# Two norms before the experts: where the second factor is multiplied in, and which engine applies the first

## The chip, the cores and the metric

One core of one Trainium2 chip. The metric is device time in microseconds (us) for one execution. Three executions of the kernel before gave 2112.01 us at the median (2111.83 to 2112.74).

## The reference

A graph layer and then a mixture-of-experts layer over 6250 nodes with 256 features. Only the second is touched by the change, together with the addition between the two. Cut to what matters:

```
x = x + gnn(layernorm(x))                      # 4 heads; the sums are divided by a denominator per head
n1 = (x - mean(x)) / sqrt(var(x) + 1e-5)       # outer norm; the router reads this
logits = n1 @ Wr + br
top 2 of 8 experts, their two softmax weights renormalised to sum 1
n2 = (n1 - mean(n1)) / sqrt(var(n1) + 1e-5)    # inner norm; the experts read this
y_e = gelu((n2 * g_e + b_e) @ W1_e + b1_e) @ W2_e + b2_e
x = x + sum over the 2 chosen experts of weight * y_e
```

As `n1` has mean 0 in each row, `n2` is `n1` times one number per row, 1 / sqrt(var(n1) + 1e-5). The kernels compute that number from `var(x)` alone.

## The kernel before, in words

Nodes stand in NT = 49 tiles of 128 rows (one row in each partition). Five stages follow each other, with all engines meeting between two stages: nodes and plan, the edge sums (`aggregate`), routing (`route`), the slot table (`slot_table`), and the experts (`experts`). Inside a stage each engine runs its own list of instructions in the order in which the code writes it, and semaphores alone tie the lists together. No scheduler moves anything, so the order of the code on each engine is the order of the work.

**Routing** goes over seven chunks of seven tiles. VectorE divides the sums of a chunk by the denominators (L1227, four instructions, one for each head). GpSimd adds them to x (L1212). VectorE takes the statistics (L1232 to L1250). ScalarE takes two square roots (L1341, L1342), the outer norm's factor `rstd` and the inner norm's factor `rin`. VectorE applies the outer norm tile by tile (L1260, into `xt`). TensorE transposes each tile (L1376). ScalarE copies the transposed tile out (L1349, `rxT`) and then multiplies the untransposed one by `rin` (L1350, `xnorm`), which SyncE stores to `xnd` in HBM. After the seven tiles TensorE forms the logits, transposed (L1383), ScalarE copies them out (L1355), TensorE turns them back (L1391), ScalarE copies again (L1358), and only then does TensorE begin the next chunk. After the last chunk VectorE picks the two experts of each node for all 49 tiles together (from L1284), TensorE counts the nodes of each expert (L1396, L1397), and VectorE computes each node's slot and, at the end, the expert of each slot tile (`erow`, L1329 to L1332).

**The slot table** turns node-to-slot into slot-to-node (`token`, `dest`), bound by small matmuls. In this stage the experts' weights are loaded, too.

**Experts** has ETL = 56 tiles of 256 slots, two halves of 128 (T = 2) each. A row of `xnd` is 256 features and two weights (XW = 258 numbers). The order on each engine for tile n is:

- GpSimd: gather the rows of tile n+3 into one of four buffers (L1623, two indirect DMAs), then add the finished tile n to the output (L1612, two indirect DMAs, which wait until ScalarE has weighed both halves of y). In the list this reads: add(n-1), gather(n+3), add(n), gather(n+4).
- TensorE: first layer of tile n+1 (L1648), transposes of tile n+2 (L1637, wait for the gather's semaphore `x_in`), second layer of tile n (L1659).
- ScalarE: gelu of tile n+1 (L1701, eight instructions), then the weighing of y of tile n (L1713, two instructions).
- VectorE: splits h of tile n+1 into two 16-bit parts (L1748, L1750) in halves, with the affine map of tile n+2 between the halves (L1730 to L1742), then takes y of tile n out of PSUM (L1778).

The waits that tie these together, in the words of the code:

```python
pool.wait_ge(y_gated, T * (n + 1))      # GpSimd, ahead of add(n)
pe.wait_ge(x_in[(s + 2) % R], ...)      # TensorE, ahead of the transposes of tile n+2
act.wait_ge(y_out, T * n + 2 + T)       # ScalarE, ahead of the weighing of tile n
```

## Time and profile before

The profiled execution took 2113.99 us, of which 2112.2 us are the span of the trace that all rows count in.

| what | value |
|---|---|
| time, median of 3 | 2112.01 us |
| profiled execution, its span | 2113.99 us, 2112.2 us |
| TensorE matmul busy | 1510.0 us (71%) |
| VectorE busy | 1340.3 us (63%) |
| GpSimd busy | 1321.3 us (63%) |
| ScalarE busy | 1042.0 us (49%) |
| chain that ended last: hps L1648, yps L1659 | 14%, 14% of the span |

Busy shares are averages over five stages with different limits. In the trace the routing stage lies between 1297 and 1416 us, the slot table between 1416 and 1467 us, and the experts from there to the end. DVE is VectorE, ACT is ScalarE, POOL is GpSimd, SP is SyncE, PE is TensorE's matmuls.

### The profile page before, as it was taken

The numbers are of one execution on the slowest core, as the hardware profiler recorded it, in microseconds if no ns is written. First come the engines' busy times: TensorE is split into PE (matmuls) and PEld (weight loads), VectorE is DVE, ScalarE is ACT, GpSimd is POOL, SyncE is SP. The second block draws the span as 40 slices with busy tenths as digits, with TensorE's granted clock in tenths as the row PEclk, the third lists the DMA queues.
The fourth block names the chain that finished last, engine by engine and source line by source line (L and its number), as shares of the span: only waits on it lengthen the run. The fifth ranks groups of instructions, "written<-read, shape, count | busy, mean of one in ns | idle before, by whom it ended". The sixth has DMA issues, their size and how long they took to land. (4 is left out here: it accounts for less than half of the span.)

```text
span 2112.2 us, 38581 instructions
## 1 busy us (share of the span) xinstructions
PE 1510.0 (71%) x8406; PEld 1110.0 (53%) x8407; DVE 1340.3 (63%) x3350; ACT 1042.0 (49%) x3606; POOL 1321.3 (63%) x1207
## 2 busy tenths in 40 slices
PE   6810256666766677676666564847999999999998
PEld 6600133443434344344334342215888888888887
DVE  7612556766766676676666678854666666666665
ACT  1500267677667767757556644531333333333333
POOL 4776777777777777777777742301455556555555
PEclk9955577767767776777777776765999999999999
DMA  6412456556555655644444421538122232222231
GB/s 231 147 41 74 149 164 170 151 159 172 160 154 165 175 151 159 172 113 111 110 114 110 110 72 36 171 47 351 30 47 45 45 49 46 45 44 46 46 48 24
DMA packets 144258, 235.15 MB, mean 111 GB/s; under 512 B 36177, under 2 KB 105049, under 8 KB 141722
## 3 DMA queue, kind: packets, MB, share of 16 engines
q0 software_dynamic: 65248, 143.26, 28.7%
q1 hardware_dynamic: 78906, 90.95, 12.9%
q14 instruction: 93, 0.76, 0.1%
q8 instruction: 11, 0.18, 0.0%
HBM read 179.62 MB, written 56.35 MB: 112 GB/s over the span
## 5 line engine op out<-in xcount | busy, mean ns | idle before, releaser
L990 POOL DMA_INDIRECT z<-zt,srcV x832 | 801.3, 963 | 263.9 <-issue 179.5
L1083 PE MATMUL ups<-z,hot 128*128 128x260 f32 x1664 | 631.6, 532 | 205.5 <-ACT z L1008 157.5
L1008 ACT ACTIVATE z<-z 128x64 f32<-128x64 f32 x2496 | 606.6, 332 | 5.3 <-ACT z L1020 4.8
L1083 PEld LDWEIGHTS ups<-z,hot 128*128 128x128 f32 x1664 | 397.0, 260 | 401.4 <-DVE acc L887 227.5
L887 DVE TENSOR_TENSOR acc<-ups,acc 128x260 f32 x832 | 349.6, 420 | 240.3 <-PE ups L1083 221.8
L1612 POOL DMA_INDIRECT out_dram<-y,dest x112 | 232.7, 2078 | 243.1 <-ACT y L1713 218.2
L1648 PE MATMUL hps<-exT,w 128*128 128x256 f16 x2736 | 310.3, 274 | 6.8 <-issue 5.5
L1659 PE MATMUL yps<-w,hparts 128*128 x2688 | 302.6, 273 | 0.0
L1648 PEld LDWEIGHTS hps<-exT,w 128*128 x2736 | 267.1, 98 | 43.2 <-issue 11.0
L1659 PEld LDWEIGHTS yps<-w,hparts 128*128 128x128 f16 x2688 | 262.8, 98 | 30.0
L1701 ACT ACTIVATE h<-hps,b1T 128x256 f32<-128x256 f32 x456 | 185.1, 472 | 61.7 <-PE hps L1648 45.9
L1713 ACT ACTIVATE y<-y,slot_gate 128x256 f32<-128x256 f32 x112 | 50.8, 500 | 325.7 <-DVE y L1778 325.7
L1748 DVE CAST hparts<-h 128x1024 f16<-128x1024 f32 x114 | 82.9, 727 | 165.5 <-ACT h L1701 165.5
L1623 POOL DMA_INDIRECT xs<-xnd,token x116 | 131.5, 1134 | 84.5 <-POOLq L1406 49.5
L1013 ACT ACTIVATE factor<-now_max 1x256 f32<-1x256 f32 x26 | 10.8, 414 | 288.0 <-DVE now_max L852 288.0
L862 DVE TENSOR_TENSOR hot<-row_ps,dstV 128x512 f32<-128x512 f32 x208 | 142.9, 687 | 12.1 <-issue 5.4
L1750 DVE TENSOR_TENSOR hparts<-h,hparts 128x1024 f16<-128x1024 f32 x114 | 139.7, 1225 | 3.9
L1053 PE MATMUL col_ps<-ident,es_cols 128*128 128x128 f32 x26 | 12.0, 463 | 118.2 <-DVE es_cols L791 118.2
L892 DVE TENSOR_TENSOR z<-z,ex_ps 128x256 f32<-128x256 f32 x208 | 84.9, 408 | 0.0
L1778 DVE SCALAR_TENSOR_TENSOR y<-yps,b2b 128x256 f32<-128x256 f32 x112 | 42.3, 419 | 52.5 <-PE yps L1659 52.5
L523 POOL DMA_INDIRECT numberI<-ids,tile_ix x50 | 51.8, 1035 | 36.7 <-DMA ids<-srcI 21.8
L1053 PEld LDWEIGHTS col_ps<-ident,es_cols 128*128 128x128 f32 x26 | 4.7, 179 | 130.7 <-DVE es_cols L791 103.0
(323 smaller groups left out, 1510.2 us busy)
## 6 DMA issues: line engine op xcount, KB each, us to landing
wraw<-in_L_ffn_W_dram SPq DMA_DIRECT2D x64, 256.0 KB, 4.1
wsplit<-wparts SPq DMA_DIRECT2D x64, 256.0 KB, 3.2
w<-wsplit SPq DMA_DIRECT2D x16, 1024.0 KB, 22.0
z<-zt,srcV POOLq DMA_INDIRECT x832
xnd<-xnorm SPq DMA_DIRECT2D x7, 896.0 KB, 4.9
x<-in_x_dram SPq DMA_DIRECT2D x6, 896.0 KB, 10.0
out_dram<-x SPq DMA_DIRECT2D x6, 896.0 KB
zt<-zsb SPq DMA_DIRECT2D x7, 520.0 KB, 3.2
```

The source lines that it names most:

```text
L862: dve.tensor_tensor(hot[:, b, :, :], iota.unsqueeze(1).to_broadcast([P, HB, P]), K["dstV"][:, bass.ds(g * GV + HB * k, HB)].unsqueeze(2).t ...
L887: dve.tensor_tensor(rows, ups[j % NB][:, 0:ZW], rows, ALU.add).then_inc(added, 1)
L892: dve.tensor_tensor(part, part, ex.unsqueeze(2).to_broadcast([P, HEADS, FH]), ALU.mult).then_inc(v_scaled, 1)
L990: pool.indirect_dma_start(out=z[:, g % 2, j, :], out_offset=None, in_=zt[:, :], in_offset=bass.IndirectOffsetOnAxis(ap=K["srcV"][:, n:n + ...
L1008: ins = act.activation(part, part, ACT.Copy, scale=z[:, h, j, D + hd:D + hd + 1])
L1083: pe.matmul(ups[j % NB][:, 0:ZW], hot[:, (j // HB) % 2, j % HB, :], z[:, h, j, :], start=True, stop=True).then_inc(multiplied, 1)
L1612: pool.indirect_dma_start(out=out[:, :], out_offset=bass.IndirectOffsetOnAxis(ap=K["dest"][:, T * n + t:T * n + t + 1], axis=0), in_=y[:, ...
L1623: pool.indirect_dma_start(out=xs[:, n % R, t, :], out_offset=None, in_=xnd[:, :], in_offset=bass.IndirectOffsetOnAxis(ap=K["token"][:, of: ...
L1648: mm = pe.matmul(out, w1[:, bass.ds(e, 1), wp, k, m * P:(m + 1) * P].rearrange("p a h -> p (a h)"), xT[:, s % B, xp, k, :], start=(q == 0) ...
L1659: mm = pe.matmul(yps[t][:, 0:D], hp[:, hpart, s % B, m, t * P:(t + 1) * P], w2[:, bass.ds(e, 1), wp, m, :].rearrange("p a d -> p (a d)"), ...
L1701: act.activation(h[:, m, :], hps[m // 2][:, (m % 2) * EP:(m % 2 + 1) * EP], ACT.Gelu, bias=b1T[:, bass.ds(e, 1), m], scale=1.0 / SC).then_ ...
L1750: dve.tensor_tensor(hp[:, 1, s % B, ms, :], h[:, ms, :], hp[:, 0, s % B, ms, :], ALU.subtract).then_inc(h_split, 1)
```

## The change: what it does, and the diff

1. **The addition of the sums** moves from GpSimd to VectorE (`add_sums`), one instruction for each chunk.
2. **The outer norm** moves from VectorE to ScalarE, as one activation with a scale and a bias per row. VectorE computes the bias (`shifts`). ScalarE's list interleaves the norm of tile t with the copy of the transposed tile t-1. The copy by `rin` is gone, SyncE stores `xt` itself, and `xt` and `rxT` have two buffers of a chunk each.
3. **TensorE in routing** puts the logits of chunk c-1 behind the second transposed tile of chunk c, and their turning back behind the sixth. The logits stay in PSUM; VectorE adds the bias from there.
4. **Choosing and counting** is done in two parts (four chunks, then three), the scan over tiles is one instruction over the chosen flags instead of eight over the counts, and `erow` is computed in the slot table's stage, behind VectorE's last one-hot instruction.
5. **The inner factor** is stored with the row (`gate[:, :, 2]`, XW = 259). In the experts' stage ScalarE multiplies it into the gathered rows in place (`norm`, two instructions for each tile), and TensorE's transposes wait for that.

```diff
-XW = D + 2
+XW = D + 3
@@ route, GpSimd
-            with pool.Fori(0, NT // C) as c:
-                tiles = bass.ds(c * C, C)
-                pool.wait_ge(divided, c * HEADS + HEADS)
-                pool.tensor_tensor(X[:, tiles, :], X[:, tiles, :], K["acc"][:, tiles, 0:D], ALU.add).then_inc(x2_ready, 1)
@@ route, VectorE
+            def add_sums(c):
+                tiles = slice(c * C, (c + 1) * C)
+                dve.wait_ge(divided, (c + 1) * HEADS)
+                dve.tensor_tensor(X[:, tiles, :], X[:, tiles, :], K["acc"][:, tiles, 0:D], ALU.add).then_inc(x2_ready, 1)
...
+            def shifts(c):
+                at = slice(c * C, (c + 1) * C)
+                dve.wait_ge(root, 2 * c + 1)
+                dve.scalar_tensor_tensor(out=shift[:, at], in0=mv[:, at, 0], scalar=-1.0, in1=rstd[:, at],
+                                         op0=ALU.mult, op1=ALU.mult).then_inc(shifted, 1)
             divide(0)
             for c in range(NT // C):
+                add_sums(c)
+                moments(c)
                 if c + 1 < NT // C:
                     divide(c + 1)
-                statistics(c)
-                moments(c)
-                if c:
-                    apply(c - 1)
-            apply(NT // C - 1)
+                shifts(c)
...
+            for part, (c0, c1) in enumerate(PARTS):
...
+                dve.wait_ge(lg_ready, c1)
...
+            after(dve.tensor_tensor_scan(flat[0], flat[1], flat[2], 0.0, ALU.mult, ALU.add))
...
-            for e in range(NE):
-                after(dve.tensor_tensor_scan(upto[:, :, e], total[:, :, e], zero[:, :], 0.0, ALU.add, ALU.add))
@@ route, ScalarE
+            for c in range(NT // C):
+                roots(c)
+                act.wait_ge(shifted, c + 1)
+                if c >= 2:
+                    act.wait_ge(xn_out[c % 2], c // 2 * 16)
                 for j in range(C):
-                    act.wait_ge(turned, c * C + j + 1)
-                    act.activation(xT[:, j, :], tps[j % 2][:, 0:D], ACT.Copy).then_inc(xT_ready, 1)
-                    act.activation(xnorm[:, j, :], xt[:, j, :], ACT.Copy, scale=rin[:, bass.ds(c * C + j, 1)]).then_inc(xn_made, 1)
+                    t = c * C + j
+                    act.activation(xt[:, c % 2, j, :], X[:, t, :], ACT.Identity, bias=shift[:, t:t + 1], scale=rstd[:, t:t + 1]).then_inc(xt_ready, 1)
+                    if t:
+                        keep(t - 1)
+                    if c and j == 3:
+                        keep_logits(c - 1)
@@ experts, TensorE
-            pe.wait_ge(x_in[0], 16 * T)
+            pe.wait_ge(normed, T)
...
-                    pe.wait_ge(x_in[(s + 2) % R], (16 * T) * i + 16 * T * ((s + 2) // R + 1))
+                    pe.wait_ge(normed, n * T + 3 * T)
                     turn(s + 2)
@@ experts, ScalarE
+            def norm(s, round_):
+
+                act.wait_ge(x_in[s % R], round_ * (16 * T))
+                for t in range(T):
+                    act.activation(xs[:, s % R, t, 0:D], xs[:, s % R, t, 0:D], ACT.Copy, scale=xs[:, s % R, t, D + 2:XW]).then_inc(normed, 1)
+
+            for s in range(R - 1):
+                norm(s, 1)
...
-            with act.Fori(0, ETL // B) as i:
-                for s in range(B):
-                    n = i * B + s
+            with act.Fori(0, ETL // R) as i:
+                for s in range(R):
+                    n = i * R + s
                     e = expert_of(n + 1)

                     act.wait_ge(h_split, 4 * n + 4)
                     gelu(n + 1, e)
+                    norm(s + R - 1, i + (s + R - 1) // R + 1)
                     weigh(n, s)
```

Two places show what the engines' lists become. First ScalarE in the experts' stage, from the last gelu instruction of a tile to the end of the weighing. Before (`y_out` and `gate_made` are what the weighing waits for):

```order
L1701 ACTIVATE h<-hps,b1T 128x256
L1710 ISA
L1713 ISA [waits gate_made,y_out]
L1713 ACTIVATE y<-y,slot_gate 128x256
L1713 ISA
L1713 ACTIVATE y<-y,slot_gate 128x256
```

And of the changed kernel (`slots_in0` is the semaphore of the gather of tile n+3):

```order
L1726 ACTIVATE h<-hps,b1T 128x256
L1734 ISA
L1736 ACTIVATE xs<-xs 128x256 [waits slots_in0]
L1736 ACTIVATE xs<-xs 128x256
L1743 ISA
L1746 ISA [waits gate_made,y_out]
L1746 ACTIVATE y<-y,slot_gate 128x256
L1746 ISA
L1746 ACTIVATE y<-y,slot_gate 128x256
```

The two multiplications of tile n+3 stand between the gelu of tile n+1 and the weighing of tile n, and the first of them waits for a gather. GpSimd's list keeps its order around that gather.

Second TensorE in the routing stage, from the sixth tile of a chunk to the logits. Before (a loop over chunks; `rtps` holds a transposed tile, `ltps` the transposed logits, `lps` the logits turned back):

```order
L1376 MATMUL rtps0<-ident,xt 128x128 [waits rxT_ready,xt_ready]
L1376 MATMUL rtps0<-ident,xt 128x128
L1383 MATMUL ltps0<-rxT,wr 8x512 [waits rxT_ready]
L1383 MATMUL ltps0<-rxT,wr 8x512
L1383 MATMUL ltps1<-rxT,wr 8x384 [waits rxT_ready]
L1383 MATMUL ltps1<-rxT,wr 8x384
```

And of the changed kernel, from the second tile of chunk 1 on:

```order
L1400 MATMUL rtps0<-ident,xt 128x128 [waits rxT_ready,xt_ready]
L1400 MATMUL rtps0<-ident,xt 128x128
L1381 MATMUL ltps0<-rxT,wr 8x512 [waits rxT_ready]
L1381 MATMUL ltps0<-rxT,wr 8x512
L1381 MATMUL ltps1<-rxT,wr 8x384 [waits rxT_ready]
L1381 MATMUL ltps1<-rxT,wr 8x384
L1400 MATMUL rtps1<-ident,xt 128x128 [waits rxT_ready,xt_ready]
L1400 MATMUL rtps1<-ident,xt 128x128
```

The logits of a chunk now stand between the second and the third tile of the next one, so the third tile's transposes are queued behind them.

## Rows read from the trace of the kernel before

**Rows 1.** The page: the chain that ended last, by line.

```profile
PE hps L1648 14%; PE yps L1659 14%; PE etps L1637 1%; DMA xs<-xnd,token 0%; POOLq L1546 0%; POOL out_dram L1612 0%; POOL xs L1623 0%; DVE exT L1740 0%; DVE xe L1735 0%; ACTq L1546 0%; DVEq L1546 0%; DVE exT L1738 0%; ACT h L1701 0%; ACTq L1705 0%; ACTq L1715 0%
```

**Rows 2.** Stretches (columns named in the first row): slot table, experts.

```profile
core 0: us, PE busy (x) PEld busy (x) DVE busy (x) ACT busy (x) POOL busy (x), PEclk, DMA share, GB/s
...
1416.00:1467.00 51.00, 40.66 (x196) 27.66 (x196) 27.83 (x44) 11.22 (x7) 1.36 (x3) 0.50 0.98 330
1499.00:2103.00 604.00, 601.13 (x5489) 537.54 (x5486) 378.89 (x658) 228.13 (x550) 353.41 (x218) 1.00 0.28 45
```

**Rows 3.** Timeline (start, duration, engine, what, idle before): routing, first chunks.

```profile
1298.99 8.13 DVE L1227 TENSOR_TENSOR acc<-acc,rden 128x448 f32<-128x448 f32 x8
1301.54 4.04 POOL L1212 TENSOR_TENSOR x<-x,acc  x1 [4.08 <-DVE acc L1227]
...
1312.17 2.18 DVE L1227 TENSOR_TENSOR acc<-acc,rden 128x448 f32<-128x448 f32 x4
...
1319.42 2.30 DVE L1260 TENSOR_SCALAR xt<-x,rmv,rrstd 128x256 f32<-128x256 f32 x7
...
1350.33 2.22 DVE L1227 TENSOR_TENSOR acc<-acc,rden 128x448 f32<-128x448 f32 x4
```

**Rows 4.** Timeline: routing, the last two chunks.

```profile
1376.30 4.87 PE L1383 MATMUL ltps<-rxT,wr 128*8 128x512 f32 x8
...
1377.68 2.35 DVE L1260 TENSOR_SCALAR xt<-x,rmv,rrstd 128x256 f32<-128x256 f32 x7 [7.89 <-ACT rrstd L1341]
...
1382.98 0.38 ACT L1349 ACTIVATE rxT<-rtps 128x256 f32<-128x256 f32 x1 [0.33 <-PE rtps L1376]
...
1383.66 0.37 ACT L1349 ACTIVATE rxT<-rtps 128x256 f32<-128x256 f32 x1
```

**Rows 5.** Timeline: VectorE from the first choosing instruction to the stage's end.

```profile
1392.97 0.57 DVE L1284 TENSOR_TENSOR lg<-lg,brb 128x392 f32<-128x392 f32 x1 [12.88 <-issue]
...
1400.77 0.23 DVE L1299 TENSOR_SCALAR both<-both,tri 128x8 f32<-128x8 f32 x1
...
1404.81 2.34 DVE L1311 TENSOR_TENSOR_SCAN upto<-total,rzero 128x49 f32<-128x49 f32 x8
...
1415.54 0.21 DVE L1332 TENSOR_SCALAR erow<-trow 1x128 int32<-1x128 f32 x1
```

**Rows 6.** Timeline: VectorE in the slot table, behind its last one-hot instruction.

```profile
1462.94 0.27 DVE L1499 COPY found<-scps 128x112 f32<-128x112 f32 x1 [8.32 <-PE scps L1535]
```

**Rows 7.** Timeline: experts, one tile from weighing to weighing.

```profile
1763.21 0.91 ACT L1713 ACTIVATE y<-y,slot_gate 128x256 f32<-128x256 f32 x2 [5.82 <-DVE y L1778]
...
1764.94 1.69 POOL L1612 DMA_INDIRECT out_dram<-y,dest  x1 [4.00 <-ACT y L1713]
...
1766.93 2.33 POOL L1612 DMA_INDIRECT out_dram<-y,dest  x1 [0.30 <-issue]
...
1770.89 1.02 POOL L1623 DMA_INDIRECT xs<-xnd,token  x1 [0.30 <-issue]
...
1774.13 0.91 ACT L1713 ACTIVATE y<-y,slot_gate 128x256 f32<-128x256 f32 x2 [5.82 <-DVE y L1778]
```

**Rows 8.** The gathers' tile `xs`, 1769 to 1772 us: time from issue to landing.

```profile
DMA to landing us min/median/max: 2.8/2.8/2.8
```

**Rows 9.** Timeline: experts, a tile whose GpSimd issues take longest.

```profile
1597.89 0.91 ACT L1713 ACTIVATE y<-y,slot_gate 128x256 f32<-128x256 f32 x2 [5.82 <-DVE y L1778]
...
1606.22 1.58 POOL L1623 DMA_INDIRECT xs<-xnd,token  x1 [0.30 <-issue]
```

**Rows 10.** Timeline: the last weighing and the adds behind it.

```profile
2104.36 0.91 ACT L1713 ACTIVATE y<-y,slot_gate 128x256 f32<-128x256 f32 x2 [5.82 <-DVE y L1778]
2106.05 1.57 POOL L1612 DMA_INDIRECT out_dram<-y,dest  x1 [6.55 <-ACT y L1713]
```

**Rows 11.** Timeline: experts, TensorE's first two first layers.

```profile
1477.82 7.59 PE L1648 MATMUL hps<-exT,w 128*128 128x256 f16 x48 [2.66 <-issue]
...
1486.65 5.41 PE L1648 MATMUL hps<-exT,w 128*128 128x256 f16 x48 [1.25 <-ACT h L1701]
```

More of the change, by code:

```diff
@@ L1200, in _ @@
             sp.wait_ge(x2_out, 16 * (NT // C + 2))
-            sp.wait_ge(xn_out, 16 * (NT // C))
+            for b in range(2):
+                sp.wait_ge(xn_out[b], 16 * ((NT // C + 1 - b) // 2))
         @block.gpsimd
@@ new lines, in moments @@
+                dve.wait_ge(ln_step, ln.n)
+                for t in range(c * C, (c + 1) * C):
+                    dve.bn_aggr(mv[:, t, :], stats[:, t, :]).then_inc(ln_step, ln.one())
+                dve.wait_ge(ln_step, ln.n)
+                by_norm(dve.tensor_scalar(vinv[:, at], mv[:, at, 1], EPS, None, ALU.add))
+                by_norm(dve.reciprocal(vinv[:, at], vinv[:, at]))
+                by_norm(dve.tensor_tensor(inner[:, at], mv[:, at, 1], vinv[:, at], ALU.mult))
+                by_norm(dve.tensor_scalar(inner[:, at], inner[:, at], EPS, None, ALU.add))
@@ L1279, in _ @@
             whole = [P, NT, NE]
[L1280 to L1282 removed]
+            dve.memset(zero[:, :], 0.0).then_inc(step, n.one())
+            after(dve.memset(runs[:, :, :], 1.0))
+            after(dve.memset(runs[:, :, 0:1], 0.0))
             dve.wait_ge(par_in, 32)
[L1284 removed]
@@ new lines, in _ @@
+            dve.wait_ge(tri_done, 1)
+            after(dve.tensor_scalar(both[:, :, NT - 1], both[:, :, NT - 1], tri[:, TAIL:TAIL + 1], None, ALU.mult))
+            K["both_at"] = n.n
+            flat = [t[:, :, :].rearrange("p e t -> p (e t)") for t in (upto, runs, both)]
+            after(dve.tensor_tensor_scan(flat[0], flat[1], flat[2], 0.0, ALU.mult, ALU.add))
+            K["upto_at"] = n.n
+            after(dve.tensor_tensor(place[:, :, :], upto[:, :, :], both[:, :, :], ALU.subtract))
@@ L1305, in _ @@
+            dve.wait_ge(p2_done, 1)
+            dve.wait_ge(step, n.n)
+            for k in range(2):
+                dve.tensor_reduce(pick[:, k, :], hot[:, k, :, :], AX.X, ALU.add).then_inc(step, n.one())
+            dve.wait_ge(step, n.n)
+            dve.tensor_copy(K["slot"][:, :, 0:NT], pick[:, :, :]).then_inc(step, n.one())
             after(dve.tensor_scalar(K["gate"][:, :, 0], p2[:, :], 1.0, None, ALU.add))
@@ L1361, in _, with keep @@
-            root_of(0)
-            for c in range(NT // C):
-                chunk(c, last=c == NT // C - 1)
+                act.activation(rstd[:, at], vinv[:, at], ACT.Sqrt).then_inc(root, 1)
+                act.activation(K["gate"][:, at, 2], inner[:, at], ACT.Sqrt).then_inc(root, 1)
+            def keep(t):
+                c, j = t // C, t % C
+                act.wait_ge(turned, t + 1)
+                act.activation(xT[:, c % 2, j, :], tps[t % 2][:, 0:D], ACT.Copy).then_inc(xT_ready, 1)
@@ L1615, in add @@
                         compute_op=ALU.add).then_inc(y_added, 16)
-            for n in range(ETL + 2):
+            for n in range(ETL + 3):
                 if n >= R:
```

251 lines of the change are left out of this document (116 added, 135 removed).

## The prediction

> **What bounds the kernel now.** I read the chain that ended last, then the table of stretches, then the timelines of routing and of one tile of the experts. In the chain the reader is to see TensorE's two layers and nothing else behind the experts' start [rows 1]. The stretches say how tightly: 601.1 us of matmuls in 604 us of the experts' stage, at a granted clock of 1.00 [rows 2]. From the 25th weighing (1763.21) to the 56th (2104.36) a tile takes 341.15 / 31 = 11.0 us [rows 7, 10]. So nothing done for the experts' other engines can gain there; they can only lose. Routing is bound otherwise: at its start by VectorE and GpSimd in turn, from the middle on by the ring of ScalarE and TensorE, since VectorE waits 7.89 us for ScalarE's root ahead of its last chunk [rows 3, 4], and at its end by VectorE alone [rows 5]. The slot table is bound by matmuls, and VectorE waits 8.32 us for them [rows 6].
>
> **Routing, part by part.** These gains count in full, since each stage begins when the one before has ended.
>
> *Start.* From the first division (1298.99) to the first normed tile (1319.42) pass 20.4 us [rows 3]. Eight divisions take 8.13 us there while GpSimd adds for 4.04 us beside them; four take 2.22 us where nothing stands beside them, so the eight would take 4.4 [rows 3]. In the new order: four divisions 2.2, the addition on VectorE, statistics at most 5.1 (from the end of the eight divisions, 1307.12, to 1312.17), four more divisions 2.2, the shift 0.2, which waits for a root taken meanwhile. The addition has no row on VectorE. It has 1792 elements in a partition against 4 x 448 = 1792 of the four divisions, so 2.2 us is its upper end and some 1.8 its lower; I take 2.0. Sum 11.7, less 0.7 since one small instruction of the statistics is stretched by GpSimd: 11.0. Gain 9.4 us.
>
> The Trainium skill (GPSIMD Engine Reference, Key points) has it that GpSimd shares its SBUF interfaces with VectorE, and contends with VectorE's instructions of two SBUF inputs. By that the stretch ends with GpSimd's addition; the trace agrees, 8.13 against 4.4 us [rows 3].
>
> *Chunks.* The new VectorE work of a chunk is 2.0 + 5.1 + 2.2 + 0.2 = 9.5 us at most. But TensorE's list now has the logits of the last chunk between tile 2 and tile 3. From the chunk's shift on: two tiles normed and transposed 1.9 us, logits 4.87 [rows 4], tile 3 transposed and copied 0.7, ScalarE's two copies of logits 1.1, then three more pairs of norm and copy at 0.68 each (1382.98 to 1383.66) with a wait each for TensorE, 2.0 to 2.4, then the roots and the shift 0.4: 11.0 us. Before, the seven chunks' first normed tiles lie (1377.68 - 1319.42) / 6 = 9.7 us apart [rows 3, 4]. The ring stays closed, only elsewhere: the next chunk's roots are queued behind all of this chunk's ScalarE work, and VectorE's shift waits for them. Six intervals cost 9.0 (the first has no logits) + 5 x 11.0 = 64.0, so the last chunk starts at 1298.99 + 11.0 + 64.0 = 1374.0, against 1377.68 [rows 4]: of the 9.4 us, 3.7 are left. The last chunk itself now has two blocks of logits, 17.7 us from shift to choosing instead of 15.3 (1377.68 to 1392.97). Left: 1.3 us. Bounds: with the ring at VectorE's 9.5 the gain would be 9, with logits started later it would be -4.
>
> *Choosing and counting.* Before, 22.8 us from 1392.97 to 1415.75 [rows 5]. Thirteen instructions on 392 elements take 7.8 (to 1400.77). Only 21 of 49 tiles are left for the last part, the other 28 are done under the last chunk; by width alone 3.3, by count alone 7.8; with a part of each duration fixed I take 4.8. Then: mask 0.25, one scan of 392 (the eight took 2.34 together, so 1.0 to 2.3, I take 1.0), the matmuls 3.8 (4.0 us lie between 1400.77 and 1404.81), place 0.6, two products 1.1, two sums 1.1, a cast 0.2, the gates 0.95 (they stood beside TensorE before, now behind the slots): 9.0. The three instructions for `erow`, 2.7 us, are now covered by the 8.32 us of VectorE's wait in the slot table [rows 6]; without that cover they would cost 2.7. Gain 22.8 - 13.8 = 9.0 us, bounds 5 and 11.
>
> Routing gains 1.3 + 9.0 = 10.3 us; with the bounds 4 to 19.
>
> **The experts' stage.** ScalarE gets two multiplications more for each tile, 0.91 us like the weighing's two [rows 7]; its idle time is 5.82 us ahead of each weighing, so the work itself costs nothing. What costs is where the wait stands. The multiplication of tile n+3 waits for its gather and is queued ahead of the weighing of tile n. GpSimd issues gather(n+3) behind add(n-1), and add(n-1) waits for the weighing of tile n-1. That closes a ring from weighing to weighing that TensorE has no part in. Its length, from one tile [rows 7, 8]:
>
> - weighing of n-1 starts, add(n-1) starts: 1764.94 - 1763.21 = 1.73
> - two adds and one gather are issued, until the second gather's issue: 1770.89 - 1764.94 = 5.95
> - its landing: 2.8
> - ScalarE wakes and multiplies twice: 0.1 + 0.9, then the weighing of n starts.
>
> Together 11.5 us, against the 10.92 between these two weighings (1774.13 - 1763.21). In the tile with the slowest issues the second gather starts 8.33 us after the weighing and is issued for 1.58, 0.56 longer: 8.33 + 0.56 + 2.8 + 1.0 = 12.7 [rows 9]. These are the two ends by rows. VectorE's instructions, which stretch the issues (2.33 beside 1.57 where VectorE is done, [rows 7, 10]), follow the gelu, and the gelu follows the weighing; so when the weighing slips against TensorE, they slip with it and the issues stay as long. As the affine map need no longer wait for the transposes, VectorE runs a little closer up, as in the slow tile. I take 12.0, a little under the middle. It costs 12.0 - 11.0 = 1.0 us for each of the 55 steps from first weighing to last: 55 us. TensorE can run ahead by about 4 us at first, but the end hangs on the last weighing and its adds, so nothing of that is got back. Then TensorE waits about 1 us for each tile, for the multiplied rows or for the affine map behind them.
>
> The Trainium skill (DMA: Bandwidth & Descriptors, Anatomy of one DMA) puts a DMA of GpSimd at 2.0 us plus its bytes by 436 kB/us. For 128 rows of 1036 bytes that would be an estimate of 2.3 us, half a microsecond off the ring I take, and half off the loss; the trace has 2.8 from issue to landing [rows 8], and the measurement decides.
>
> The stage's start: the first rows are multiplied before the first transposes, 1.0 us. The table load for gelu and three rows' work lie in ScalarE's idle time. Rows of 1036 instead of 1032 bytes: nothing.
>
> **Sum**, against the profiled execution: 2114.0 - 10.3 + 1.0 + 55 = 2159.7. That execution is 2.0 us above the median of the runs, so I predict 2157 us, 2.1% slower.
>
> **The rivals.**
>
> *The ring does not close: faster.* If the phase of VectorE's work moves so that the issues are not stretched, four uncontended ones fit: adds at 1.57 each [rows 10] instead of 1.69 and 2.33 take 0.9 us off, the ring is 10.6 us, shorter than TensorE's 10.92, and the multiplications are free. Then only routing and the start count: 2112 - 10.3 + 1.0 = 2103 us. It decides at a ring of 11.2 us. For it: 11.5 is near. Against it: the argument on the phase above, and the shortest ring by rows is 11.5. Chance 0.11.
>
> *A shorter or a longer ring.* At 11.5 the loss is 0.5 x 55 = 27 us, time 2130; at 12.7 it is 93 us, time 2196. They are ends of the same case as the forecast. I give 11.2 to 11.7 a chance of 0.25, 11.7 to 12.3 one of 0.33, above 12.3 one of 0.22.
>
> *The clock falls.* TensorE's new waits could take it from the granted 1.00 to the lower level, 1.2 GHz, at each tile. The stage's first layer, after a wait of 2.66 us in a stretch with gaps, took 7.59 us for 48 matmuls, the second, after a wait of 1.25, took 5.41 [rows 11]. If each first layer took 2.2 us more, a tile would take 13.2 or more and the loss were 121 us: 2224 us. Against it: 1.25 us of wait did no harm, and the new waits are about 1 us. Chance 0.06.
>
> *Routing gains more than the ring costs*, with the ring of 11.5 at its short end and routing at 19: within a few us of no change. Chance 0.03.
>
> **How the numbers follow.** A measurement of this kernel tells 0.2%, 4.2 us, from no change. Faster: 0.11 for the open ring and 0.01 of the last rival, 0.12; same 0.02; slower 0.86. The range is 2120 to 2198: from a ring of 11.4 with routing at its better end to one of 12.7 with routing at its worse. It leaves out the first and the third rival and little else.
>
> **What the profile after would show.** In the experts' stage, an idle time of ScalarE ahead of the multiplication L1736 that ends with the DMA of `xs`; weighings 12.0 us apart; GpSimd's idle time ahead of the adds longer than the 4.0 us of before [rows 7], since its ring leaves it waiting for the weighing; TensorE busy 90 to 93% of the stage with waits for ScalarE or VectorE; a granted clock of 1.00. In routing, 11 us from the first division to the first normed tile; chunks 11 us apart; the stage 10 us shorter; no DVE time added behind the slot table's matmuls. It is wrong if the weighings stay 11.0 us apart, if VectorE's add takes over 3 us, or if the chunks of routing follow at 9.5 us.

## The result and the profile after

The changed kernel takes 2174.29 us (median of four runs, 2172.70 to 2178.13) beside 2112.03 us for the kernel before on the same chip: a ratio of 1.030, 95% interval 1.0287 to 1.0313. It is 62 us slower; 45 us were forecast (2157 us), and the measured time lies in the range of 2120 to 2198 us. The profiled execution took 2174.69 us, its span is 2173.0 us.

The page, the chain that ended last, by engine and by line (it answers to [rows 1]):

```profile
PE 9%; POOL 7%; issue 5%; DMA 5%; DVE 4%; ACT 2%; ACTq 1%; DVEq 0%; POOLq 0%
PE hps L1673 8%; POOL out_dram L1639 5%; DMA xs<-xnd,token 5%; POOL xs L1650 2%; DVE hparts L1782 1%; DVE xe L1769 1%; ACT h L1726 1%; PE yps L1684 1%; ACT y L1746 1%; DVE exT L1774 1%; DVE exT L1772 1%; ACTq L1726 0%; ACT xs L1736 0%; ACTq L1730 0%; DVEq L1769 0%
```

Before, the two layers held 28% of the span and everything else in the experts' stage 1% or less. Now GpSimd's adds, the landing of the gathers and GpSimd's gathers stand in the chain: the ring of the prediction, link by link. The waits of the experts' stage, 1500 to 2100 us (in total, times, longest), and the stretch from the first weighing to the last:

```profile
ACT xs L1736 <- DMA xs<-xnd,token: 373.6, 49, 8.6
DVE hparts L1782 <- ACT h L1726: 258.0, 49, 6.2
...
PE hps L1673 <- DVE exT L1774: 48.4, 47, 1.1
...
1488.00:2165.00 677.00, 612.61 (x5497) 532.13 (x5494) 375.96 (x662) 253.89 (x661) 377.65 (x220) 1.00 0.25 41
```

ScalarE waits for the gather ahead of each multiplication, 7.6 us a tile. TensorE pays 1.0 us a tile, and it is named as waiting for VectorE's affine map, not for the gather: the gather's lateness reaches it through two engines. TensorE is busy 612.6 of 677 us, where it was 601.1 of 604 [rows 2]; the granted clock is still 1.00. One turn of the ring, from the timeline (it answers to [rows 7, 9]):

```profile
2039.26 0.91 ACT L1736 ACTIVATE xs<-xs 128x256 f32<-128x256 f32 x2 [7.61 <-DMA xs<-xnd,token]
...
2040.07 0.89 ACT L1746 ACTIVATE y<-y,slot_gate 128x256 f32<-128x256 f32 x2
...
2041.79 1.69 POOL L1639 DMA_INDIRECT out_dram<-y,dest  x1 [4.41 <-ACT y L1746]
...
2043.42 1.23 DVE L1784 TENSOR_TENSOR hparts<-h,hparts 128x1024 f16<-128x1024 f32 x1
2043.78 2.40 POOL L1639 DMA_INDIRECT out_dram<-y,dest  x1 [0.30 <-issue]
...
2046.48 1.23 POOL L1650 DMA_INDIRECT xs<-xnd,token  x1 [0.30 <-issue]
...
2047.53 1.23 DVE L1784 TENSOR_TENSOR hparts<-h,hparts 128x1024 f16<-128x1024 f32 x1
2048.01 1.58 POOL L1650 DMA_INDIRECT xs<-xnd,token  x1 [0.30 <-issue]
2051.49 0.91 ACT L1736 ACTIVATE xs<-xs 128x256 f32<-128x256 f32 x2 [7.62 <-DMA xs<-xnd,token]
2052.30 0.89 ACT L1746 ACTIVATE y<-y,slot_gate 128x256 f32<-128x256 f32 x2
```

The weighing has lost its wait (5.82 us before), since it stands behind the multiplication. To the second gather's issue 2048.01 - 2040.07 = 7.94 us, to the multiplication 3.48, to the weighing 0.81: 12.23 us. VectorE's two subtractions start within 0.5 us of the second add and the second gather, the two issues that are long (2.40 and 1.58 us). The first weighing stands at 1488.65 and the last at 2164.83, so the mean is 676.18 / 55 = 12.29 us; 44 of the 55 distances lie between 12.1 and 12.3, and eight between 12.7 and 13.2. In those eight the second gather lands 4.1 to 4.4 us from its issue, in the usual turn 3.3 to 3.4 us. They are the gathers of tiles 12, 26, 33, 45 and 52 to 55 (counted from 0), and in the kernel before the same eight are the late ones behind the stage's start (3.6 to 4.2 us from issue). So the lateness goes with the tile that is gathered and not with the ring; why these tiles, was not tested.

Routing, from the timeline: VectorE's start, ScalarE's first normed tile, and VectorE from choosing to the stage's end (it answers to [rows 3, 5]):

```profile
1299.78 2.23 DVE L1223 TENSOR_TENSOR acc<-acc,rden 128x448 f32<-128x448 f32 x4
1302.04 2.03 DVE L1228 TENSOR_TENSOR x<-x,acc 128x1792 f32<-128x1792 f32 x1
...
1310.39 1.09 ACT L1361 ACTIVATE xt<-x,rshift,rrstd 128x256 f32<-128x256 f32 x2 [1.87 <-DVE rshift L1252]
...
1389.73 0.33 DVE L1280 TENSOR_TENSOR lg<-lps,brb 128x168 f32<-128x168 f32 x1 [10.38 <-PE lps L1391]
...
1394.87 0.97 DVE L1301 TENSOR_TENSOR_SCAN upto<-runs,both 128x392 f32<-128x392 f32 x1
...
1400.08 1.56 DVE L1320 TENSOR_TENSOR chosen<-chosen,place 128x392 f32<-128x392 f32 x2
...
1403.66 0.23 DVE L1331 TENSOR_TENSOR gate<-p,gate 128x49 f32<-128x49 f32 x1
```

First normed tile 10.6 us behind the first division (20.4 before), choosing 89.95 us behind it (93.98 before), and choosing to the end 14.2 us (22.8 before): routing is 12.7 us shorter. `erow` (L1523) is now made at 1445.15, inside the slot table, ahead of a wait of VectorE of 5.78 us for the matmuls that was 8.32 us before [rows 6]; the slot table is as long as before. The start of the experts' stage (it answers to [rows 11]):

```profile
1467.21 8.11 PE L1673 MATMUL hps<-exT,w 128*128 128x256 f16 x48 [2.78 <-issue]
...
1476.53 5.41 PE L1673 MATMUL hps<-exT,w 128*128 128x256 f16 x48 [1.21 <-ACT h L1726]
```

In all, against the profiled execution of before: routing -12.7, its start 0.8 later, first gather to first weighing 33.3 instead of 31.7 (+1.6), 55 distances of 12.29 instead of 11.01 us (+70.6): +60.3 us of a difference of 60.8 in the span.

### The profile page after: what moved, and what is told of

Its sections match the earlier page's. It is cut to its first block and busy times, and to the rows that moved or that the text cites. A ratio compares the mean times of both kernels' runs of the same rounds, so it can differ in the third digit from the quotient of the medians.

```text
span 2173.0 us, 38543 instructions
## 1 busy us (share of the span) xinstructions
PE 1510.5 (70%) x8408; PEld 1098.3 (51%) x8409; DVE 1324.4 (61%) x3320; ACT 1074.4 (49%) x3717; POOL 1318.7 (61%) x1202
## 3 DMA queue, kind: packets, MB, share of 16 engines
q1 hardware_dynamic: 78906, 90.97, 12.8%
## 5 line engine op out<-in xcount | busy, mean ns | idle before, releaser
L1083 PE MATMUL ups<-z,hot 128*128 128x260 f32 x1664 | 622.2, 525 | 203.4 <-ACT z L1008 155.2
L1083 PEld LDWEIGHTS ups<-z,hot 128*128 128x128 f32 x1664 | 390.8, 257 | 398.1 <-DVE acc L887 223.1
L1639 POOL DMA_INDIRECT out_dram<-y,dest x112 | 226.9, 2026 | 290.6 <-ACT y L1746 263.6
L1782 DVE CAST hparts<-h 128x1024 f16<-128x1024 f32 x114 | 91.9, 806 | 297.3 <-ACT h L1726 297.3
L1736 ACT ACTIVATE xs<-xs 128x256 f32<-128x256 f32 x118 | 53.4, 500 | 441.9 <-DMA xs<-xnd,token 441.9
L1650 POOL DMA_INDIRECT xs<-xnd,token x118 | 161.6, 1370 | 85.2 <-POOLq L1424 49.5
L1726 ACT ACTIVATE h<-hps,b1T 128x256 f32<-128x256 f32 x456 | 171.7, 475 | 5.9 <-PE hps L1673 3.2
L862 DVE TENSOR_TENSOR hot<-row_ps,dstV 128x512 f32<-128x512 f32 x208 | 142.7, 686 | 11.5 <-issue 5.3
L1053 PE MATMUL col_ps<-ident,es_cols 128*128 128x128 f32 x26 | 11.9, 457 | 128.1 <-DVE es_cols L791 128.1
```

The lines of the kernel that those rows point to most:

```text
L862: dve.tensor_tensor(hot[:, b, :, :], iota.unsqueeze(1).to_broadcast([P, HB, P]), K["dstV"][:, bass.ds(g * GV + HB * k, HB)].unsqueeze(2).t ...
L1083: pe.matmul(ups[j % NB][:, 0:ZW], hot[:, (j // HB) % 2, j % HB, :], z[:, h, j, :], start=True, stop=True).then_inc(multiplied, 1)
L1639: pool.indirect_dma_start(out=out[:, :], out_offset=bass.IndirectOffsetOnAxis(ap=K["dest"][:, T * n + t:T * n + t + 1], axis=0), in_=y[:, ...
L1650: pool.indirect_dma_start(out=xs[:, n % R, t, :], out_offset=None, in_=xnd[:, :], in_offset=bass.IndirectOffsetOnAxis(ap=K["token"][:, of: ...
L1726: act.activation(h[:, m, :], hps[m // 2][:, (m % 2) * EP:(m % 2 + 1) * EP], ACT.Gelu, bias=b1T[:, bass.ds(e, 1), m], scale=1.0 / SC).then_ ...
L1782: dve.tensor_copy(hp[:, 0, s % B, ms, :], h[:, ms, :]).then_inc(h_split, 1)
```

## The experiments

Theory (ring): the loss is one of order. ScalarE's multiplication waits for a gather that GpSimd issues only behind the adds of the tile before, and these wait for a weighing that stands behind ScalarE's multiplication. Rivals: the work itself (ScalarE's two multiplications a tile, wider rows, one more tile in the loops); the routing's part; and, for the ring's length, the memory or the queue as against VectorE's instructions. Ratios are against the kernel before, run on the same chip in the same rounds. The distances are from first to last weighing, divided by 55; routing runs from VectorE's first instruction of the stage to its first of the slot table.

| run | median us | ratio (95%) | distance us | routing us |
|---|---|---|---|---|
| before | 2112.03 | 1 | 11.01 | 119.1 |
| after | 2174.29 | 1.030 (1.0287 to 1.0313) | 12.29 | 106.5 |
| e1_late_norm | 2105.53 | 0.9954 (0.9941 to 0.9967) | 11.01 | 106.5 |
| e2_gather_first | 2103.96 | 0.9953 (0.9939 to 0.9967) | 11.01 | 105.3 |
| e3_no_factor | 2105.59 | 0.9957 (0.9943 to 0.9971) | 11.01 | 109.6 |
| e4_only_experts | 2191.88 | 1.0365 (1.0350 to 1.0380) | 12.37 | 119.7 |
| e5_dose | 2250.48 | 1.0653 (1.0639 to 1.0668) | 13.59 | 106.8 |
| e6_dose_late | 2107.21 | 0.9976 (0.9967 to 0.9985) | 11.03 | 105.2 |
| e7_short_low | 2109.75 | 0.9988 (0.9979 to 0.9997) | 11.08 | 106.6 |
| e8_second_in_route | 2104.13 | 0.9960 (0.9947 to 0.9974) | 11.01 | 109.3 |
| e9_pool_adds | 2113.64 | 1.0004 (0.9995 to 1.0014) | 11.01 | 115.2 |
| e10_split_logits | 2096.83 | 0.9924 (0.9910 to 0.9937) | 11.01 | 100.3 |
| e1_again | 2104.71 | 0.9965 (0.9951 to 0.9979) | 11.01 | 106.0 |
| e11_all_in_route | 2103.84 | 0.9952 (0.9939 to 0.9965) | 11.01 | 107.7 |

**Does the order close the ring?** e1_late_norm turns two calls of ScalarE round:

```diff
-                    norm(s + R - 1, i + (s + R - 1) // R + 1)
                     weigh(n, s)
+                    norm(s + R - 1, i + (s + R - 1) // R + 1)
```

> The changed kernel, with ScalarE's two multiplications of tile n+3 moved behind the weighing of tile n; every instruction and every wait is still there. Ring theory (weighing, add, gather, multiplication, weighing: 12.29 us from weighing to weighing against TensorE's 11.01): the gather's landing no longer stands ahead of the weighing, the period falls back to 11.0 and the time by 55 x 1.28 = 70 us, from 2174.3 to 2104. Rival theory, that the work costs (0.9 us more of ScalarE for each tile, a second wait for TensorE's transposes, rows of 1036 bytes): nothing changes, 2174. A mixture, the weighing's delay only in part: between 2115 and 2160.

e2_gather_first leaves ScalarE alone and opens the ring on GpSimd, which issues the gather of tile n+3 ahead of the adds of tile n-1:

```diff
-            for n in range(ETL + 3):
+            for n in range(ETL + R):
...
-                if R - 1 <= n < ETL + R - 1:
-                    add(n - R + 1)
+                if R <= n:
+                    add(n - R)
```

> The changed kernel, ScalarE's order untouched; on GpSimd the gather of tile n+3 goes ahead of the add of tile n-1 instead of behind it. Ring theory: the gather no longer waits for a weighing, the ring is cut at its other side, the period is 11.0 again and the time 2104 us, as with the other cut. Work theory: 2174. If the place of the multiplications ahead of the weighing costs by itself (the weighing starts 0.9 us later, gelu of the next tile with it) without the ring: a few us above the other cut at most, as ScalarE was idle 5.8 us ahead of the weighing.

e3_no_factor leaves the second norm's factor out altogether (no `norm`; TensorE waits for the gathers):

```diff
-                    pe.wait_ge(normed, n * T + 3 * T)
+                    pe.wait_ge(x_in[(s + 2) % R], (16 * T) * i + 16 * T * ((s + 2) // R + 1))
...
-                    norm(s + R - 1, i + (s + R - 1) // R + 1)
```

> The changed kernel without the inner factor: ScalarE multiplies nothing in the experts' stage (the second norm's factor is left out of the result), and TensorE waits for the gathers as before. What is left is the routing stage and rows of 1036 bytes. From the two traces routing is 12.6 us shorter, against 0.8 us that the stage begins later in the changed kernel's trace: 2112.0 - 12.6 + 0.0 = 2099 to 2101 us. By the prediction's own sum (routing 10.3 us) 2101.7. If routing's gain were taken back by what follows (weights' load, slot table): 2112.

e4_only_experts is the kernel before with the experts' part of the change alone (rows with a third extra column, which holds 1.0, and the changed lists of ScalarE, TensorE and GpSimd):

```diff
+            after(dve.memset(K["gate"][:, :, 2], 1.0))
...
+                    norm(s + R - 1, i + (s + R - 1) // R + 1)
                     weigh(n, s)
```

> The kernel before, routing untouched, with only the experts' part of the change: a third number goes with each row (1.0), and ScalarE multiplies it in, ahead of the weighing, with the changed order and waits. Ring theory: 55 x 1.28 = 70 us and 1.2 us at the stage's start on top of 2112.0: 2183 us, 9 to 12 above the changed kernel. If part of the loss came from the new routing stage: less than 2175.

Measured: either cut, each at another link of the ring, gives back the whole 1.28 us a tile; and e1 and e2, which do the multiplications in full, are as fast as e3, which does none. So the work costs nothing and the order costs all. e4 has the loss without the new routing, 55 x (12.37 - 11.01) = 75 us, a little more than in the changed kernel; by its ratio it stands at 2189 us where 2183 were expected. e3, by its ratio 2103 us, lies a little above the 2099 to 2101 expected of it. The waits of e1 in the experts' stage:

```profile
ACT y L1746 <- DVE y L1812: 319.3, 55, 5.8
POOL out_dram L1639 <- ACT y L1746: 239.5, 53, 5.2
```

ScalarE's wait has not gone (5.8 us a tile). It has moved back to the weighing, where it waits for the product itself, as in the kernel before; a wait for that holds up nothing that the product needs.

**Does it behave as a ring?** If it does, whatever is put between weighing and landing adds its full length. e5_dose puts one more gather into a spare buffer ahead of the tile's own two; e6_dose_late has the same edit on e1's order.

```diff
+                    pool.indirect_dma_start(
+                        out=spare[:, :], out_offset=None, in_=xnd[:, :],
+                        in_offset=bass.IndirectOffsetOnAxis(ap=K["token"][:, n % ETL:n % ETL + 1], axis=0)).then_inc(spare_in, 16)
```

> The changed kernel with one more gather of 128 rows for every tile, into a spare buffer that nothing reads, issued by GpSimd ahead of the tile's own two gathers. Ring theory: the issue lies between the weighing and the landing that the next factor waits for, so the distance of two weighings grows by one issue, 1.2 to 1.9 us, from 12.2 to 13.5 to 14.2 us, and the kernel by 70 to 105 us: about 2260 us, a ratio of 1.065 to 1.08 against the kernel before. Rival (the loss is one of GpSimd's or ScalarE's amount of work, and GpSimd waits 4.4 us in every tile): the extra issue falls into that wait, 12.2 us a tile, a ratio of 1.03.

> The same extra gather for every tile, in the kernel in which ScalarE multiplies the rows after the weighing (e1_late_norm). Ring theory: there the landing has a whole tile's time before anyone waits for it, so the extra issue costs nothing: 11.0 us a tile, a ratio of 0.995. Rival (GpSimd's or the DMA engines' amount of work counts): the same increase as in e5_dose, 1.2 to 1.9 us a tile, a ratio of 1.03 to 1.05.

GpSimd's timeline in e5, one tile:

```profile
2006.02 1.69 POOL L1642 DMA_INDIRECT out_dram<-y,dest  x1 [4.37 <-ACT y L1754]
2008.01 2.40 POOL L1642 DMA_INDIRECT out_dram<-y,dest  x1 [0.30 <-issue]
2010.71 1.23 POOL L1652 DMA_INDIRECT spare_rows<-xnd,token  x1 [0.30 <-issue]
2012.24 1.58 POOL L1658 DMA_INDIRECT xs<-xnd,token  x1 [0.30 <-issue]
2014.12 0.94 POOL L1658 DMA_INDIRECT xs<-xnd,token  x1 [0.30 <-issue]
2019.45 1.69 POOL L1642 DMA_INDIRECT out_dram<-y,dest  x1 [4.38 <-ACT y L1754]
```

The ring grew by 1.29 us, the 0.94 + 0.30 us of a third gather; GpSimd still waits 4.4 us in every tile, since its idle time is part of the ring. On e1's order the same dose costs 0.02 us a tile. GpSimd's and the DMA engines' amount of work is thereby excluded. In total e6 may be slower than e1 by 0.1 to 0.2%, which these runs do not settle.

**What makes the ring 12.2 us and not 11.5?** e7_short_low leaves the changed order as it is and shortens VectorE's subtraction for the low half of h to one slice in four; the other three stay zero, so that part of the product's precision is left out.

```diff
+                one = slice(ms.start, ms.start + 1)
-                dve.tensor_tensor(hp[:, 1, s % B, ms, :], h[:, ms, :], hp[:, 0, s % B, ms, :], ALU.subtract).then_inc(h_split, 1)
+                dve.tensor_tensor(hp[:, 1, s % B, one, :], h[:, one, :], hp[:, 0, s % B, one, :], ALU.subtract).then_inc(h_split, 1)
```

> The changed kernel with VectorE's subtraction that makes the low half of h cut to one of its four slices of m (the low half of the other three stays zero, so part of the product's precision is left out; TensorE's instructions are the same). Theory A (VectorE's two-input subtractions beside them stretch GpSimd's issues and additions, which is what makes the ring 12.2 us instead of 11.5): the gathers' issues fall from 1.23 and 1.58 us towards 1.0, the second addition from 2.4 to 1.7, the distance of two weighings to between 11.0 and 11.5 us, a ratio of 0.995 to 1.015. Theory B (the stretch is the queue's or the memory's own): 12.2 us a tile, a ratio of 1.03.

One tile of e7, ScalarE, VectorE and GpSimd:

```profile
2006.21 0.91 ACT L1746 ACTIVATE y<-y,slot_gate 128x256 f32<-128x256 f32 x2
...
2007.94 1.97 POOL L1639 DMA_INDIRECT out_dram<-y,dest  x1 [4.67 <-ACT y L1746]
2009.86 0.43 DVE L1785 TENSOR_TENSOR hparts<-h,hparts 128x256 f16<-128x256 f32 x1
2010.22 1.59 POOL L1639 DMA_INDIRECT out_dram<-y,dest  x1 [0.30 <-issue]
2012.11 1.02 POOL L1650 DMA_INDIRECT xs<-xnd,token  x1 [0.30 <-issue]
2013.43 1.11 POOL L1650 DMA_INDIRECT xs<-xnd,token  x1 [0.30 <-issue]
2014.41 0.42 DVE L1785 TENSOR_TENSOR hparts<-h,hparts 128x256 f16<-128x256 f32 x1
...
2016.33 0.91 ACT L1736 ACTIVATE xs<-xs 128x256 f32<-128x256 f32 x2 [4.66 <-DMA xs<-xnd,token]
```

The second add falls from 2.40 to 1.59 us and the gathers from 1.23 and 1.58 to 1.02 and 1.11; the first add is 0.28 us longer here. From the weighing to the next multiplication it is 2016.33 - 2006.21 = 10.1 us, and with 0.8 of multiplying the ring is 10.9 us, down from 12.2 and no longer than TensorE's 10.92. All but 0.07 us a tile of the loss goes, with no instruction moved. VectorE's work as such was no bound, since in the changed kernel it waits 5 us in every tile for ScalarE's gelu. So the stretch is VectorE's doing: theory A. How often it strikes goes with the ring as well. GpSimd's adds and gathers between 1500 and 2090 us (mean ns of one behind the busy time), in the changed kernel:

```profile
L1639 POOL DMA_INDIRECT out_dram<-y,dest x96 | 194.8, 2029 | 229.0 <-ACT y L1746 204.5 <-issue 24.5
L1650 POOL DMA_INDIRECT xs<-xnd,token x96 | 134.3, 1399 | 29.3 <-issue 29.3
```

and in e1, where VectorE's subtractions are the full ones but the ring is open:

```profile
L1639 POOL DMA_INDIRECT out_dram<-y,dest x108 | 180.1, 1668 | 262.3 <-ACT y L1746 235.0 <-issue 27.3
L1650 POOL DMA_INDIRECT xs<-xnd,token x106 | 117.2, 1106 | 32.3 <-issue 28.6 <-DVE chosen_gate L1764 3.4 <-DMA out_dram<-y,dest 0.3
```

With the ring closed, both subtractions lie over the issues in nearly every turn; with it open, they do so in fewer. That the ring itself brings this about fits VectorE's place behind the gelu and the gelu's behind the weighing, but no run moves the subtractions against the issues while the ring is closed, so this part is argued and not shown.

**Can the second factor stay in the routing stage?** e8_second_in_route has the changed kernel's routing with ScalarE's seven multiplications by the second factor for each chunk, and the experts' part of the kernel before.

```diff
+                    if c and j == 3:
+                        second(c - 1)
...
             keep(NT - 1)
+            second(NT // C - 1)
             keep_logits(NT // C - 1)
```

> The changed kernel's routing, but ScalarE multiplies the second norm's factor in there, seven tiles of the chunk before while it would wait for the logits, and the experts' part is that of the kernel before. Ring theory: the experts' part goes back to 11.0 us a tile; the start of it loses the 1.2 us that the factor's wait put there, so about 1 us under e1_late_norm, a ratio of 0.994 to 0.996. Rival (ScalarE's seven multiplications, some 3 us a chunk, do not fit between the logits and the transposes): each of seven chunks is up to 3 us longer, the routing gain of 10 us is gone, and the ratio is 1.000 to 1.006.

The ratio, 0.9960, lies in the range of the ring theory and not in the rival's, and it is the same as that of e1 (0.9954 and 0.9965) within the intervals. The six intervals between chunks take 62.7 us, as in e1 (62.8 us), and from the first gather to the first weighing it is 31.2 us, against 33.3 in the changed kernel. Routing was 109.3 us, though, some 3 more than in e1. ScalarE at the last chunk:

```profile
1389.08 2.89 ACT L1363 ACTIVATE xnorm<-xt,rin 128x256 f32<-128x256 f32 x7
1392.31 0.59 ACT L1354 ACTIVATE lgT<-ltps 8x512 f32<-8x512 f32 x1 [0.35 <-PE ltps L1393]
```

The last chunk's multiplications stand ahead of the copies of logits that VectorE's choosing waits for, but the copy behind them still waits 0.35 us for TensorE. So they are not what made the stage longer. e3 shows the same: it has no multiplication by the second factor at all, and its routing is 109.6 us. From the last chunk's first normed tile to choosing it is 19.6 us in both, and 16.6 us in e1. What differs is TensorE. Its last block of logits, in e3, in e8 and in e1:

```profile
1387.81 5.48 PE L1381 MATMUL ltps<-rxT,wr 128*8 128x512 f32 x8
1388.69 5.48 PE L1393 MATMUL ltps<-rxT,wr 128*8 128x512 f32 x8
1385.59 4.87 PE L1381 MATMUL ltps<-rxT,wr 128*8 128x512 f32 x8
```

and the block before it took 5.72, 5.72 and 4.15 us. The granted clock over the last block was 0.58 in e3 and in e8 and 0.66 in e1; in e2, where it was 1.00, the same eight matmuls took 3.17 us. (1.00 is the level of 2.4 GHz, 0.50 that of 1.2 GHz; a value between is a mean over both.) Executions of the same routing code differ in where the long blocks fall. Their six intervals add up to 62.4 to 62.9 us everywhere, but the last chunk takes 15.6 us in e2, 16.6 in e1 and 19.6 in e3, and that is the spread of 105.2 to 109.6 us in the table. Beside a block as short as e1's, where ScalarE waited 2.69 us ahead of that copy, the multiplications' 2.89 us would stand over by some 0.2 us, an estimate.

**What made the routing gain?** e9_pool_adds is e1 with the sums added by GpSimd, as before the change; e10_split_logits is e1 with the two halves of a chunk's logits apart in TensorE's list; e1_again is their measure.

```diff
+            with pool.Fori(0, NT // C) as c:
+                tiles = bass.ds(c * C, C)
+                pool.wait_ge(divided, c * HEADS + HEADS)
+                pool.tensor_tensor(X[:, tiles, :], X[:, tiles, :], K["acc"][:, tiles, 0:D], ALU.add).then_inc(x2_ready, 1)
...
-                dve.tensor_tensor(X[:, tiles, :], X[:, tiles, :], K["acc"][:, tiles, 0:D], ALU.add).then_inc(x2_ready, 1)
```

> e1_late_norm with one part of the routing undone: the sums are added to x by GpSimd again, as in the kernel before. The prediction's account of the start: from the first division to the first normed tile 11.0 us with VectorE's addition of 2.0 us, 20.4 us before with GpSimd's of 4.0 and a second chunk's eight divisions (8.1 us) ahead of the first moments. If the order of VectorE's instructions made most of that gain, the start is now some 2.5 to 4 us longer than in e1_late_norm (13 to 15 us), GpSimd's later additions are hidden beside the divisions or stretch them (8.1 instead of 4.4 us each), and VectorE, 2.0 us a chunk freer, makes up nothing or loses up to 3 us a chunk: a ratio of 0.996 to 1.004. Rival (GpSimd's addition itself made the gain): the routing stage is 9 us or more longer at its start, a ratio of 1.000 or more from that alone.

```diff
-                if c and j == 1:
-                    logits(c - 1)
-                if c and j == 5:
+                if c and j in (1, 4):
+                    logits(c - 1, (j // 3,))
+                if c and j == 6:
                     turn_logits(c - 1)
```

> e1_late_norm with the two halves of a chunk's logits apart in TensorE's queue: the first after the next chunk's tile 1, the second after its tile 4 (before, both after tile 1), the turning after tile 6, and ScalarE's copies after tiles 3 and 6. Theory A (ScalarE's wait of 3.5 to 5.1 us in each chunk behind the eight products of the logits, with two turned tiles as all its store, is what makes a chunk 10.4 us): a chunk falls to 8.5 to 9.7 us, the stage by 4 to 10 us, a ratio of 0.990 to 0.994. Theory B (VectorE, with divisions, additions and moments of about 10 us a chunk, sets the interval): the chunks stay at 10.4 us, a ratio of 0.995 to 0.996.

> e1_late_norm once more, as the measure for the two others on the same chip: a ratio of 0.995 to 0.996.

e9 loses 9.2 us of routing. Its first normed tile comes at 12.8 us instead of 10.6, so 7.6 us of the start's gain of 9.8 are VectorE's order and 2.2 are the adder. The other 7 us go in the chunks, where VectorE waits for GpSimd, and in one place stands still beside it:

```profile
1343.38 3.95 POOL L1208 TENSOR_TENSOR x<-x,acc  x1 [6.49 <-DVE acc L1227]
1343.43 3.93 DVE L1252 SCALAR_TENSOR_TENSOR rshift<-rmv,rrstd 128x7 f32<-128x7 f32 x1 [0.33 <-ACT rrstd L1338]
```

The shift of 7 elements a partition, 0.16 us elsewhere, takes 3.93 us: it started beside GpSimd's addition and ended with it, and ScalarE waited 3.89 us for it.

e10 is the fastest kernel here, 0.8% under the one before. ScalarE ahead of its copy of the third tile, in e10:

```profile
1342.22 0.38 ACT L1346 ACTIVATE rxT<-rtps 128x256 f32<-128x256 f32 x1 [2.71 <-PE rtps L1402]
```

In e1_again the like wait is 3.85 us. Six intervals between chunks take 58.0 instead of 62.4 us and the last chunk 15.2 instead of 16.5. Theory A holds: the stage is 5.6 us shorter and the ratio is in its range, though the later chunks, at 8.8 to 10.4 us, are mostly over the 8.5 to 9.7 it gave. The one of 8.8 us is the one whose first half of the logits ran at a granted clock of 1.00; at 0.58 the same four matmuls took 1.3 us more:

```profile
1329.65 1.88 PE L1383 MATMUL ltps<-rxT,wr 128*8 128x512 f32 x4
1338.42 3.15 PE L1383 MATMUL ltps<-rxT,wr 128*8 128x512 f32 x4
```

e11_all_in_route puts e8 and e10 together, with the last seven multiplications behind the copies of logits:

```diff
             keep(NT - 1)
-            second(NT // C - 1)
             keep_logits(NT // C - 1)
+            second(NT // C - 1)
```

> e8_second_in_route (second norm's factor multiplied in by ScalarE in the routing stage, experts as before) with two edits: the halves of the logits apart as in e10_split_logits, and the last chunk's seven multiplications (2.89 us) behind ScalarE's last copies of logits instead of ahead of them. Theory (each multiplication stands in a time in which ScalarE waits, the last ones beside VectorE's choosing): routing as long as in e10_split_logits, 100.3 us, and 1.2 us off the experts' start: a ratio of 0.991 to 0.9925. Rival (ScalarE's wait for the logits is down to 2.7 us there, so 2.9 us more of work lengthens six chunks by 0.5 to 1.5 us each): routing of 103 to 109 us, a ratio of 0.993 to 0.996.

The rival was right: routing of 107.7 us. The last multiplications are hidden now (15.2 us from the last chunk's first normed tile to choosing, as in e10), but the six intervals take 65.4 us instead of 58.0. In each of these chunks ScalarE has 2.89 us of work where the split had left it 2.7 us of wait, and VectorE waits longer for the root, ahead of the last chunk 5.80 us where e10 has 4.19:

```profile
1375.09 0.17 DVE L1254 SCALAR_TENSOR_TENSOR rshift<-rmv,rrstd 128x7 f32<-128x7 f32 x1 [5.80 <-ACT rrstd L1341]
```

Two edits that each gain or cost nothing alone wanted the same idle time. That is not all of the 7.4 us: in three of the chunks the second half of the logits took 2.6 to 2.7 us at a granted clock of 0.50 to 0.54, where e10 has 1.46 us at 1.00, and ScalarE waited 2.1 to 2.4 us for it behind its multiplications. How much of the loss is ScalarE's work and how much the clock, these runs do not separate.

## Why the prediction was right or wrong

- *The bound and the ring*: right. TensorE was displaced by the ring named, through the links named, and e1, e2 and e5 show each of its properties.
- *The ring's length*: the mis-sized term. 12.0 us were taken, 12.29 measured: 55 x 0.29 = 16 us of the 17 us by which the forecast was short (the forecast's own sum ends in 2157.7). (Routing was 2.4 us better; the stage's start 0.6 and routing's 0.8 us worse; and the profiled execution lay 0.4 and not 2.0 us above the median.) The step that failed is "a little under the middle" of 11.5 and 12.7, chosen because VectorE "runs a little closer up". In 52 of the 55 turns the second add and the two gathers took about 2.40, 1.23 and 1.58 us. That is close to the slow tile of [rows 9], but not the same. GpSimd's two adds in that tile, before:

```profile
1599.63 1.96 POOL L1612 DMA_INDIRECT out_dram<-y,dest  x1 [3.94 <-ACT y L1713]
1601.90 2.48 POOL L1612 DMA_INDIRECT out_dram<-y,dest  x1 [0.31 <-issue]
```

With the ring closed the first add takes 1.69 us, as in the tile of [rows 7], so the second gather starts 7.94 and not 8.33 us behind the weighing; and from the landing to the weighing it was 0.85 us, not 1.0. That makes the 12.7 us of the long end into the 12.2 us of the usual turn. The ring settled in one pattern that is neither of the two ends, and a middle between them came within 0.2 us of it without showing it; that part is luck. That VectorE's phase sets the price was in the prediction, and e7 shows it; that the ring holds the phase fast is argued. The eight longest turns, with the late gathers, make up the last 0.1 us of the mean.
- *The range*: its ends do not follow from the terms that it names. A ring of 11.4 with routing at 19 comes to 2116 us and one of 12.7 with routing at 4 to 2203 us, not 2120 and 2198. The measured time lies within either.
- *The rival of the open ring* (2103 us) did not come. Its sum of routing and start was good: 2103 us is near what e1 and e2 measure (2104 to 2106), which open the ring by order. Its ring of 10.6 us without stretched issues was not reached: in e7 the first add is 1.97 us, the ring 10.9 and the mean distance 11.08 us, and the kernel took 2110 us.
- *Routing's start*: 10.6 us, forecast 11.0; the addition 2.03 us, forecast 2.0. The small instruction that GpSimd's addition stretched took 1.32 us before (L1241, at 1310.07) and 0.17 us now, 1.15 less where 0.7 were taken off; that is the difference.
- *Chunks*: six intervals of 62.8 us, forecast 64.0; the last chunk 16.6, forecast 17.7. The ring of logits, copies and root is what was described (VectorE waits 2 to 4 us for the root); its turns were 10.3 to 12.1 us where 11.0 stood. The forecast took the logits at 4.87 us, from one block; here the blocks between the chunks took 4.04 to 5.71 us, and the turn of 12.1 us holds the one of 5.71, at a granted clock of 0.55, the turn of 10.3 the one of 4.04, at 0.78. That term was not a constant, and the prediction had not looked at the clock in this stage.
- *Choosing and counting*: 14.2 us, forecast 13.8. The single scan took 0.97 (1.0), but the two products 1.56 (1.1).
- *Routing in all*: 12.7 us gained where 10.3 were forecast, within the bounds of 4 to 19. The runs with the same routing lie between 105.2 and 109.6 us, so one execution does not tell this to better than 2 us, and nearly all of the difference lies in the last chunk, with the length of TensorE's blocks there.
- *Experts' start*: the first layer came 11.9 us behind the first gather, 10.7 before, so +1.2 where +1.0 was forecast; the first weighing +1.6.
- *The clock in the experts' stage*: granted 1.00 with a wait of 1.0 us a tile, as argued.

## What to carry to other kernels

Before an instruction that waits is put into an engine's list, follow what stands behind it round to what it waits for: an engine with half its time idle still closes a ring, and the cost is the ring less the bound, for every turn. Place such an instruction behind the one that feeds the others; here two exchanged lines are worth 3.5% of the kernel. When the ring is closed, price it between the phases that the trace shows and keep both ends in the range: here nearly every turn had one pattern, 12.2 us, and neither the fast tile of before (11.5) nor the slow one (12.7) gave it. Count an idle stretch once, as two edits that both want it do not both get it. And before a few microseconds of a stage are put down to an edit, compare the granted clock and the length of like matmuls in both traces, and look for a run without the edit that has the same length: e3 took the blame off e8's multiplications.

## What the runs showed of the hardware that was not expected

- VectorE's 1024-element subtraction with two inputs (1.23 us) stretched GpSimd's issue of an indirect DMA beside it: 2.40 us against 1.59 for the second add when it was cut to 0.43 us, 1.58 against 1.11 for the second gather.
- A VectorE instruction of 7 elements, with two inputs, took 3.93 us beside a GpSimd addition of 3.95 us, where it takes 0.16 us elsewhere (e9). A single tensor input was enough for the like in the kernel before: L1241 took 1.32 us and ended with GpSimd's addition.
- The second gather of 128 rows lands 4.1 to 4.4 us from its issue in eight tiles and 3.3 to 3.4 us in the others, with the same issues. They are the same eight tiles in the kernel before (3.6 to 4.2 us there); what sets them apart stays open.
- TensorE's eight matmuls of a chunk's logits took 3.17 us at a granted clock of 1.00 (e2), 4.04 us at 0.78 and 5.71 us at 0.55 (changed kernel). Executions of the same code put the slow ones in different chunks, which moves the length of routing by up to 4 us.
